# Graph layer with layer norm: order of the slots' work on ScalarE and VectorE, bias of 38 pairs added in PSUM, more masks on VectorE

## The chip, the cores and the metric

One core of one Trainium2 chip runs the whole kernel. The metric is the time of one execution in microseconds (us) on the device; less is better. TensorE is called PE in the profile, VectorE DVE, ScalarE ACT, GpSimd POOL, and SyncE, which issues most transfers, SP.

## What is computed

```python
hx = jnp.einsum('ni,rio->rno', x, weight)      # x: 50000 x 256, weight: 8 x 256 x 256
msg = hx[edge_type, src]                       # 12500 edges, dst sorted
agg = jax.ops.segment_sum(msg, dst, num_segments=50000)
node_repr = agg * 0.5 ** 0.5 + h_bias + (x @ loop_weight) * 0.5 ** 0.5
out = _layernorm(x + node_repr, axis=-1)       # eps 1e-5
```

Every node gets a matrix product, a bias and a layer norm. Nodes with incoming edges get the sum of their messages as well, before the norm. The identity and the factor are folded into the loop weight, and each weight's row mean is taken out of it, so that the mean of the output is zero and only the variance is needed.

## The kernel before

The work is a list of 266 numbered **slots** that `schedule` writes down. A slot `m` (a main pair) handles two tiles of 128 nodes, a slot `g` (a message pair) two tiles of 128 edges that share a relation. Up to two slots away from each other, all engines walk through the same list.

What happens to the pair of slot q:

- PE `turn(q)` (L1157) transposes the two 128x256 tiles into the PSUM bank `xt_ps[q % 2]`. It is issued in slot q - 2, and waits until `low(q-2)` has read that bank.
- ACT `copy_xt(q)` (L1013) rounds the bank to `xt_high`. DVE `low(q)` (L789) subtracts that from the bank and leaves the rest in `xt_low`.
- PE `multiply(q)` puts the product into one of the banks `y_ps`: for a main pair first a matmul of ones with the rows `bias_rows` over 512 columns (L1180), which writes the bias into the bank, then 12 matmuls of 256 columns (L1189: high by low, low by high, high by high, two halves of the input, two tiles). A message pair has no bias matmul; its weights lie at an offset that PE loads into registers from `w_offset` at the end of the slot ahead.
- A main pair then needs DVE `take_stats` (L796), after its block of two pairs `aggregate` (L810, L813), ACT `deviation` (a square root, L1037), DVE `reciprocals` (L827), ACT `norm` (L1051), which frees the bank, and SP's store. A message pair needs ACT `move_message` (L1066) and two scatters by POOL (L573).

The list has five stages. **Start-up**, slots 0 to 17: the edges are sorted by relation by one-hot masks and matmuls. There are 14 groups of 7 edge columns. For each, DVE `build_sort` makes three masks (L756, L758, L761) for PE's `sort_group` (L1229). For PE's `flag_group` (L1223), which finds the nodes without edges, ACT makes `column_of` (L1018) and someone the masks of `lane_mask`: DVE those of groups 0 to 3 (`build_lanes`, L730) and POOL those of the other ten (L602), 7 for each, as `POOL_LANES = 4` says. Between them run the products of the first 18 pairs, which are stored unnormed and are fetched again and normed later (`held`). **Slots 18 to 21** split the relation weights. **The message stage**, slots 22 to 152, mixes 53 message pairs with 78 main pairs, most often `m m g` and now and then `m m g g`. After seven more main pairs comes **the fix stage**, slots 160 to 248: a main pair and a *fix* each. A fix takes 128 messages in the order of their destination, builds with DVE a mask of equal keys (`same_keys`, L838, from a table `keys` that SP loads in 12 pieces of 512 KB), multiplies on PE (L1214), copies one row to the next fix by ACT (`carry`, L1074), adds the node's raw row (DVE L845), and norms it (DVE L850, L855, L862, L867, ACT L1079, L1085, per group of four) between a gather and a scatter by POOL (L590, L595). **The tail** has the last 11 fixes and no main pairs.

What stands in one iteration of the slot loop, before the change: ACT does `deviation`, `deviation_held`, `fix_deviation`, then `copy_xt(s+2)`, `carry`, `norm`, `move_message`, `norm_held` and `fix_norm`. DVE does `reciprocals`, `reciprocals_held`, `fix_reciprocals`, then `low(s+2)`, `take_stats`, `fix_shifts`, `aggregate` and the fix's work. Each engine works through its own list in order; a wait holds up all that follows on that engine.

Of the kernel before, what the change touches and what calls it, by code (L numbers as in the profile page):

```python
# [7 lines left out]
ALU = mybir.AluOpType  # L8
# [7 lines left out]
P = 128  # L16
# [19 lines left out]
POOL_LANES = 4  # L36
# [29 lines left out]
def gnn_layernorm_kernel(nc, x, src, dst, rel, weight, bias, loop_weight, out):  # L66
# [71 lines left out]
    key_table = nc.dram_tensor("key_table", (FTP, P), F32).ap()  # L138
    padded_dst = nc.dram_tensor("padded_dst", (KEYS,), I32).ap()

    with ExitStack() as ctx:
# [20 lines left out]
        keys = sb("keys", [P, 2, UNIT, P], F32)  # L162
# [11 lines left out]
        row_key = sb("row_key", [P, FTP], F32)  # L174
        w_offset = sb("w_offset", [1, MTP], I32)
# [27 lines left out]
        lane_of = keys[:, :, :, :].rearrange("p a b d -> p (a b d)")[:, 0:GROUP * P].bitcast(F16).rearrange("p (c l) -> p c l", l=P)  # L203
# [39 lines left out]
        key_row = placed[:, 0:P]  # L243
# [35 lines left out]
        w_ready = sem("w_ready")  # L279
        scale_made = sem("scale_made")  # L280
# [28 lines left out]
        keys_loaded = [sem(f"keys_loaded{i}") for i in range(2)]  # L309
        key_rows_ready = sem("key_rows_ready")  # L310
        key_table_out = sem("key_table_out")
# [18 lines left out]
        own_keys_loaded = sem("own_keys_loaded")  # L330
# [13 lines left out]
        masks_built = sem("masks_built")  # L344
        edge_key_ready = sem("edge_key_ready")
        repair_chain = sem("repair_chain")
        chunk_used = sem("chunk_used")

# [48 lines left out]
        def at_slot(s):  # L397
            return slots[s] if 0 <= s < len(slots) else ("-", None, ())

# [31 lines left out]
        def _(sp):  # L431
# [44 lines left out]
            def load_keys(u):  # L476
                size = min(UNIT, FTP - u * UNIT)
                sp.dma_start(keys[:, u % 2, 0:size, :].rearrange("p t k -> p (t k)"),
                             key_table[u * UNIT:u * UNIT + size, :].rearrange("t k -> (t k)").partition_broadcast(P)).then_inc(keys_loaded[u % 2], 16)
# [4 lines left out]
            for s in range(len(slots) + STORE_LATE):  # L484
# [13 lines left out]
                if s == LISTS_AT + 4:  # L498
                    sp.wait_ge(key_rows_ready, 1)
                    sp.dma_start(key_table, key_row[0:FTP, :]).then_inc(key_table_out, 16)  # L500
                if s == LISTS_AT + 10:
                    sp.wait_ge(key_table_out, 16)
                    for u in range(2):
                        load_keys(u)
# [9 lines left out]
                for f in fs:  # L514
# [3 lines left out]
                    if f % UNIT == UNIT - 1 and f // UNIT + 2 < UNITS:  # L518
                        sp.wait_ge(same_built, f + 1)
                        load_keys(f // UNIT + 2)  # L520
# [791 lines left out]
```

## Time and profile before

| | |
|---|---|
| median of 3 runs | 727.04 us (724.49 to 727.18) |
| profiled execution | 727.0 us, of which 725.0 us are the span of the trace |
| busy share of the span | PE 88%, DVE 77%, ACT 66%, POOL 71% |
| mean granted PE clock | 0.955 |
| bytes moved | 182.68 MB, mean 252 GB/s |

The profiled execution is at the median. A busy share is a mean over stages; so the stages are read apart, by the number of transposes that PE has done in a stretch (four per slot) and by what ended the waits there.

### The profile page before, as it was taken

Reading aid. Unit: us, or ns where it says so; the run is one execution under the profiler, and the core shown is the slowest. Engines: PE = TensorE matmul, PEld = TensorE weight load, DVE = VectorE, ACT = ScalarE, POOL = GpSimd, SP = SyncE. Lnnn points to the kernel's source line nnn. Section 1 sums busy time; section 2 is a strip of 40 time slices with the busy share of each in tenths; the row PEclk is TensorE's granted clock in tenths of the full one; section 3 lists DMA queues with packets and bytes.
Section 4 is the critical chain, followed back from the end, with each engine's and each line's share of the span. In section 5 each row is a group of like instructions: output and inputs, shape, how many; then the busy total and the mean of one; then the engine's idle time right before and its main releaser. Section 6 shows DMA issues by size and latency. Waiting matters only on the chain. (4 is left out here: it accounts for less than half of the span.)

```text
span 725.0 us, 15648 instructions
## 1 busy us (share of the span) xinstructions
PE 637.4 (88%) x4510; PEld 567.9 (78%) x4510; DVE 555.3 (77%) x1825; ACT 476.1 (66%) x1140; POOL 514.3 (71%) x496
## 2 busy tenths in 40 slices
PE   1998786998999899999999999999999999999440
PEld 1776566998999899999999998888787888888310
DVE  5999568676777676666666799889898999999650
ACT  3599256567676667656565667777777777777640
POOL 4999996777777777777776604667676667677573
PEclk9999799999999999999999999999999999999755
DMA  5633125798898897877777799889999999997621
GB/s 177 216 116 117 51 81 172 238 341 307 313 313 291 306 312 280 274 261 242 234 250 244 222 296 301 296 278 335 320 319 301 323 336 331 328 333 267 216 97 43
DMA packets 69953, 182.68 MB, mean 252 GB/s; under 512 B 12730, under 2 KB 28512, under 8 KB 69871
## 3 DMA queue, kind: packets, MB, share of 16 engines
q1 hardware_dynamic: 49727, 133.52, 54.7%
q0 software_dynamic: 19584, 47.23, 20.2%
q10 hardware_dynamic: 560, 0.92, 0.4%
q8 instruction: 41, 0.67, 0.4%
q14 instruction: 41, 0.34, 0.1%
HBM read 104.98 MB, written 82.97 MB: 259 GB/s over the span
## 5 line engine op out<-in xcount | busy, mean ns | idle before, releaser
L789 DVE TENSOR_TENSOR xt_low<-xt_ps,xt_high 128x512 fp32r<-128x512 f32 x231 | 158.3, 686 | 90.6 <-ACT xt_high L1013 89.5
L1189 PE MATMUL y_ps<-w_high,xt_high 128*128 128x256 f32 x712 | 201.7, 283 | 0.0
L1189 PE MATMUL y_ps<-w_high,xt_low 128*128 128x256 f32 x712 | 201.4, 283 | 0.0
L1189 PE MATMUL y_ps<-w_low,xt_high 128*128 128x256 f32 x712 | 201.3, 283 | 0.0
L595 POOL DMA_INDIRECT out_rows<-y_fix,fix_at x99 | 99.2, 1002 | 82.1 <-ACT y_fix L1085 61.4
L1013 ACT ACTIVATE xt_high<-xt_ps 128x512 fp32r<-128x512 f32 x231 | 136.1, 590 | 27.8 <-PE xt_ps L1157 27.4
L1051 ACT ACTIVATE y_out<-y_ps,rstd 128x256 f32<-128x256 f32 x356 | 147.5, 469 | 0.2 <-DVE rstd L827 0.2
L1157 PE MATMUL xt_ps<-ident,x_in 128*128 128x128 f32 (+1 forms) x784 | 121.3, 279 | 23.6 <-DMA x_in<-in_x 7.5
L1189 PEld LDWEIGHTS y_ps<-w_high,xt_low 128*128 128x128 f32 x712 | 135.9, 191 | 7.8
L1189 PEld LDWEIGHTS y_ps<-w_low,xt_high 128*128 128x128 f32 x712 | 136.4, 192 | 0.6
L566 POOL DMA_INDIRECT gathered<-in_x,src_at x105 | 110.1, 1049 | 37.2 <-issue 27.1
L1189 PEld LDWEIGHTS y_ps<-w_high,xt_high 128*128 128x128 f32 x712 | 136.2, 191 | 0.0
L796 DVE BATCH_NORM_STATS2 stats<-y_ps 128x6 f32<-128x256 f32 x356 | 133.9, 418 | 0.0
L573 POOL DMA_INDIRECT message_rows<-message_out,edge_at x105 | 106.5, 1014 | 36.4 <-issue 30.8
L590 POOL DMA_INDIRECT y_fix<-out_rows,fix_at x99 | 100.7, 1017 | 35.4 <-issue 34.8
L1157 PEld LDWEIGHTS xt_ps<-ident,x_in 128*128 128x128 f32 (+1 forms) x784 | 93.2, 144 | 28.9 <-issue 19.4
L1180 PE MATMUL y_ps<-bias_rows,ones_r 128*128 128x512 f32 x196 | 99.1, 506 | 0.8 <-ACT y_out L1051 0.7
L1037 ACT ACTIVATE std<-masked,eps 128x4 f32<-128x4 f32 x89 | 26.3, 296 | 110.1 <-DVE masked L813 104.9
L1214 PE MATMUL y_ps<-message_in,same 128*128 128x256 f32 x198 | 69.5, 435 | 23.5 <-ACT message_in L1074 20.9
L1085 ACT ACTIVATE y_fix<-y_fix,fix_shift,fix_rstd 128x256 f32<-128x256 f32 x99 | 53.5, 590 | 20.9 <-DVE fix_shift L867 20.9
L1189 PE MATMUL y_ps<-w_rel_low,xt_high 128*128 x212 | 64.7, 305 | 2.7 <-DVE w_rel_low L783 2.7
L1214 PEld LDWEIGHTS y_ps<-message_in,same 128*128 128x128 f32 x198 | 31.6, 201 | 41.2 <-issue 39.2
(166 smaller groups left out, 1060.1 us busy)
## 6 DMA issues: line engine op xcount, KB each, us to landing
out_rows<-y_out SPq DMA_DIRECT2D x97, 512.0 KB
x_in<-in_x SPq DMA_DIRECT2D x96, 512.0 KB, 5.3
message_in<-message_rows SPq DMA_DIRECT2D x99, 128.0 KB, 5.0
keys<-key_table SPq DMA_DIRECT2D x12, 512.0 KB, 7.2
column_of<-out_rows SPq DMA_DIRECT2D x9, 512.0 KB, 7.0
out_rows<-column_of SPq DMA_DIRECT2D x9, 512.0 KB, 4.3
w_rel<-in_L_gnn_weight SPq DMA_DIRECT2D x1, 2048.0 KB, 11.0
gathered<-in_x,src_at POOLq DMA_INDIRECT x105
```

What stands on the lines that cost most here:

```text
L566: nc.gpsimd.indirect_dma_start(gathered[:, c % (2 * ROWS_RING), :], None, x, bass.IndirectOffsetOnAxis(ap=src_at[:, c:c + 1], axis=0), bou ...
L573: nc.gpsimd.indirect_dma_start(message_rows, bass.IndirectOffsetOnAxis(ap=edge_at[:, c:c + 1], axis=0), message_out[:, c % (2 * OUT_RING), ...
L590: nc.gpsimd.indirect_dma_start(y_fix[:, i % FIX_RING, :], None, out[0:rows, :], bass.IndirectOffsetOnAxis(ap=fix_at[:, i:i + 1], axis=0), ...
L595: nc.gpsimd.indirect_dma_start(out, bass.IndirectOffsetOnAxis(ap=fix_at[:, i:i + 1], axis=0), y_fix[:, i % FIX_RING, :], None, bounds_chec ...
L789: nc.vector.tensor_tensor(xt_low[:, q % XT_RING, :], xt_ps[q % 2][:, :], xt_high[:, q % XT_RING, :].bitcast(F32), ALU.subtract).then_inc(l ...
L796: last = nc.vector.bn_stats(stats[:, ln_slot(b), 2 * (m % 2) + t, :], product_tile(m_at[m], t))
L1013: nc.scalar.activation(to, xt_ps[q % 2][:, :], ACT.Copy).then_inc(copied, 1)
L1051: last = nc.scalar.activation(y_tile(m, t), product_tile(m_at[m], t), ACT.Copy, scale=rstd[:, ln_slot(b), i:i + 1])
L1157: last = nc.tensor.transpose(xt_ps[q % 2][:, at_column:at_column + parts], rows[t][:, k * P:(k + 1) * P], ident[0:parts, 0:parts])
L1180: nc.tensor.matmul(y_ps[bank[q]][:, :], ones_r[:, :], bias_rows[:, :], start=True, stop=False)
L1189: return nc.tensor.matmul(to, xt[:, at_row:at_row + P], w, start=start, stop=stop)
L1214: nc.tensor.matmul(f_tile(i), same[:, i % WINDOW_RING, :], message_in[:, i % WINDOW_RING, :], start=True, stop=True).then_inc(f_product, 1)
```

## The change

1. **Order in a slot.** ACT does `copy_xt(s+2)` ahead of the three square roots, and DVE `low(s+2)` ahead of the three reciprocals.
2. **Bias.** For each main pair between the first and the last message slot that has a message slot right behind it (38 pairs, all the second of a block) PE leaves the bias matmul out, and DVE adds `bias_b` to the bank (`add_bias`, 128x512, read and written in PSUM) ahead of the statistics.
3. **Masks.** `POOL_LANES` is 6: DVE makes the masks of groups 4 and 5 too, and POOL those of groups 6 to 13.
4. **Flag groups in start-up.** `flag_group(k)` stands at step k for each k; before, the groups from 11 on came one, two and three steps later.
5. **Setup on DVE.** The zero fill of `bias_rows` and the cast to `ones_r` go ahead of the wait for the edge types. `w_high` and `w_low` are made after the edge lists, around `low(18)` and `low(19)`, and PE waits for them in slot 18.
6. **Ranks for keys.** The table that `same` is built from holds the rank of a destination in its window in 16 bits, not the key in 32: three more small instructions on DVE, one more transpose on PE, and pieces of 256 KB in place of 512 KB.

```diff
-POOL_LANES = 4
+POOL_LANES = 6
...
-        keys = sb("keys", [P, 2, UNIT, P], F32)
+        ranks = sb("ranks", [P, 2, UNIT, P], F16)
...
+        BIAS_BY_DVE = [n for n in sorted(m_at) if g_at[0] < m_at[n] < g_at[MPAIRS - 1] and at_slot(m_at[n] + 1)[0] == "g"]
+        bias_number = {n: i + 1 for i, n in enumerate(BIAS_BY_DVE)}
...
-                for group in range(GROUPS):
-                    if k == group + max(0, group - 10):
-                        step_f(group)
+                if 0 <= k < GROUPS:
+                    step_f(k)
...
+            nc.vector.tensor_copy(bias_rows[:, :], zero[:, :])
+            nc.vector.tensor_copy(ones_r[:, :], ones[:, :])
+
             dve.wait_ge(rel_in, 32)
...
-            nc.vector.tensor_copy(bias_rows[:, :], zero[:, :])
-            nc.vector.tensor_copy(ones_r[:, :], ones[:, :])
...
-            link(nc.vector.tensor_copy(w_high[:, :], w_main[:, :]))
...
-            nc.vector.tensor_tensor(w_low[:, :], w_main[:, :], w_high[:, :].bitcast(F32), ALU.subtract).then_inc(w_ready, 1)
...
+            def add_bias(m):
+                if m not in bias_number:
+                    return
+                dve.wait_ge(product, m_at[m] + 1)
+                y = y_ps[bank[m_at[m]]][:, :].rearrange("p (t d) -> p t d", t=2)
+                nc.vector.tensor_tensor(y, y, bias_b[:, :].unsqueeze(1).broadcast_to([P, 2, D]), ALU.add).then_inc(biased, 1)
+
             def take_stats(m):
...
-                dve.wait_ge(product, m_at[m] + 1)
+                if m in bias_number:
+                    dve.wait_ge(biased, bias_number[m])
+                else:
+                    dve.wait_ge(product, m_at[m] + 1)
...
-                nc.vector.tensor_scalar(same[:, i % WINDOW_RING, :], keys[:, (i // UNIT) % 2, i % UNIT, :], row_key[:, i:i + 1], None, ALU.is_equal).then_inc(same_built, 1)
+                nc.vector.tensor_scalar(same[:, i % WINDOW_RING, :], ranks[:, (i // UNIT) % 2, i % UNIT, :], row_rank[:, i:i + 1], None, ALU.is_equal).then_inc(same_built, 1)
...
+            nc.vector.tensor_copy(w_high[:, :], w_main[:, :]).then_inc(w_split, 1)
             low(HOLD)
             low(HOLD + 1)
+            dve.wait_ge(w_split, 1)
+            nc.vector.tensor_tensor(w_low[:, :], w_main[:, :], w_high[:, :].bitcast(F32), ALU.subtract).then_inc(w_split, 1)
...
+                low(s + 2)
                 if s - 2 in block_end and s - 2 >= HOLD:
                     reciprocals(block_end[s - 2])
...
-                low(s + 2)
+                if kind_before == "m" and s > HOLD:
+                    add_bias(before)
...
+                copy_xt(s + 2)
                 if s - 2 in block_end and s - 2 >= HOLD:
                     deviation(block_end[s - 2])
...
-                copy_xt(s + 2)
...
-                if kind == "m":
+                alone = kind == "g" or n in bias_number
+                if not alone:
                     nc.tensor.matmul(y_ps[bank[q]][:, :], ones_r[:, :], bias_rows[:, :], start=True, stop=False)
```

How the rows move. First DVE in the message stage, before (`xt_low` is `low`, `stats` with `mean_var` and `masked` are `take_stats` and `aggregate`, `rstd` is `reciprocals`):

```order
L827 RECIPROCAL rstd<-std 128x4
L789 TENSOR_TENSOR xt_low<-xt_ps,xt_high 128x512 x2
L796 BN_STATS stats<-y_ps 128x6 x2
L789 TENSOR_TENSOR xt_low<-xt_ps,xt_high 128x512
L796 BN_STATS stats<-y_ps 128x6 x2
L810 BN_AGGR mean_var<-stats 128x2 x4
L813 TENSOR_TENSOR masked<-mean_var,no_edge 128x4
```

and with the change:

```order
L794 TENSOR_TENSOR xt_low<-xt_ps,xt_high 128x512
L842 RECIPROCAL rstd<-std 128x4
L794 TENSOR_TENSOR xt_low<-xt_ps,xt_high 128x512
L811 BN_STATS stats<-y_ps 128x6 x2
L794 TENSOR_TENSOR xt_low<-xt_ps,xt_high 128x512
L801 TENSOR_TENSOR y_ps<-y_ps,bias_b 128x512
L811 BN_STATS stats<-y_ps 128x6 x2
L825 BN_AGGR mean_var<-stats 128x2 x4
L828 TENSOR_TENSOR masked<-mean_var,no_edge 128x4
```

The reciprocal has moved behind the subtraction, and the add in PSUM stands ahead of the statistics of the block's second pair. Next ACT in the fix stage, before (`std` is the square root, `message_in` the carried row, `y_out` the norm):

```order
L1037 ACTIVATE std<-masked,eps 128x4
L1013 ACTIVATE xt_high<-xt_ps 128x512
L1074 ACTIVATE message_in<-y_ps 1x256
L1051 ACTIVATE y_out<-y_ps,rstd 128x256 x2
L1013 ACTIVATE xt_high<-xt_ps 128x512
```

and with the change (`y_fix` is `fix_norm`):

```order
L1037 ACTIVATE xt_high<-xt_ps 128x512
L1061 ACTIVATE std<-masked,eps 128x4
L1098 ACTIVATE message_in<-y_ps 1x256
L1075 ACTIVATE y_out<-y_ps,rstd 128x256 x2
L1109 ACTIVATE y_fix<-y_fix,fix_shift,fix_rstd 128x256 x2
L1037 ACTIVATE xt_high<-xt_ps 128x512
```

The copy no longer stands behind the square root, and still stands behind the norms of the slot ahead. Last DVE in start-up with the change, where before the third and fourth L735 weren't there (it was L730, twice):

```order
L761 TENSOR_TENSOR gathered<-work 128x742
L763 TENSOR_TENSOR ranks<-work 128x896
L766 TENSOR_TENSOR gathered<-gathered,work 128x2226
L735 TENSOR_SCALAR y_fix<-work 128x128 x7
L761 TENSOR_TENSOR gathered<-work 128x742
```

Seven lane masks follow each of the first four sort builds.

## Rows read from the trace of the kernel before

**Rows 1.** PE's transposes by stretch: busy us (count), granted clock, DMA share, GB/s

```profile
160.00:300.00 140.00, 39.45 (x260) 29.26 (x260) 1.00 0.88 304
300.00:402.00 102.00, 29.61 (x198) 22.62 (x199) 1.00 0.74 239
...
443.00:566.00 123.00, 25.06 (x168) 19.42 (x168) 1.00 0.93 307
566.00:668.00 102.00, 21.01 (x142) 16.09 (x140) 1.00 0.95 321
```

**Rows 2.** Busy us by stretch: PE, PE loads, DVE, ACT, POOL; clock, DMA

```profile
160.00:300.00 140.00, 132.97 (x1074) 128.58 (x1075) 99.93 (x343) 94.05 (x226) 106.64 (x105) 1.00 0.88 304
...
443.00:566.00 123.00, 120.22 (x795) 99.55 (x796) 110.40 (x436) 93.43 (x240) 84.78 (x84) 1.00 0.93 307
566.00:668.00 102.00, 96.22 (x677) 85.64 (x675) 95.55 (x376) 76.80 (x204) 69.64 (x69) 1.00 0.95 321
```

**Rows 3.** Timeline of PE in the message stage: start us, us

```profile
329.12 0.60 PE L1157 MATMUL xt_ps<-ident,x_in 128*128 128x128 f32 x4
...
331.23 0.60 PE L1157 MATMUL xt_ps<-ident,x_in 128*128 128x128 f32 x4
...
333.11 0.60 PE L1157 MATMUL xt_ps<-ident,gathered 128*128 128x128 f32 x4
```

**Rows 4.** Waits from 140 to 400 us: total us, times, longest

```profile
ACT std L1037 <- DVE masked L813: 72.5, 37, 2.7
DVE xt_low L789 <- ACT xt_high L1013: 65.4, 100, 1.8
...
PEld xt_ps L1157 <- issue: 12.1, 19, 1.4
```

**Rows 5.** Costliest groups: count, busy us, mean ns, idle us before them

```profile
L789 DVE TENSOR_TENSOR xt_low<-xt_ps,xt_high 128x512 fp32r<-128x512 f32 x231 | 158.3, 686 | 90.6 <-ACT xt_high L1013 89.5
L838 DVE TENSOR_SCALAR same<-keys,row_key 128x128 f32<-128x128 f32 x99 | 28.7, 291 | 0.0
...
L730 DVE TENSOR_SCALAR y_fix<-work 128x128 f16<-128x128 f16 x28 | 5.1, 272 | 0.0
```

**Rows 6.** Waits in the fix stage, 460 to 560 us

```profile
DVE xt_low L789 <- ACT xt_high L1013: 9.7, 18, 0.8
ACT fix_std L1079 <- DVE fix_mean_var L855: 9.2, 8, 1.2
```

**Rows 7.** The same, 560 to 660 us

```profile
DVE xt_low L789 <- ACT xt_high L1013: 5.8, 24, 0.7
```

**Rows 8.** Timeline of DVE and ACT in one fix slot

```profile
509.72 0.66 DVE L789 TENSOR_TENSOR xt_low<-xt_ps,xt_high 128x512 fp32r<-128x512 f32 x1
...
511.15 1.09 ACT L1085 ACTIVATE y_fix<-y_fix,fix_shift,fix_rstd 128x256 f32<-128x256 f32 x2 [0.53 <-DVE fix_shift L867]
...
512.15 0.58 ACT L1013 ACTIVATE xt_high<-xt_ps 128x512 fp32r<-128x512 f32 x1
```

**Rows 9.** POOL's lane masks by stretch: busy us (count), clock, DMA

```profile
60.00:76.00 16.00, 16.00 (x7) 0.90 0.35 117
76.00:84.80 8.80, 8.80 (x15) 0.60 0.00 0
```

**Rows 10.** Timeline of start-up: DVE, and PE where it waits

```profile
63.47 1.01 DVE L756 TENSOR_TENSOR gathered<-work 128x742 f16<-128x742 f16 x1
...
67.88 0.92 DVE L756 TENSOR_TENSOR gathered<-work 128x742 f16<-128x742 f16 x1
...
77.31 0.49 PE L1223 MATMUL y_ps<-column_of,y_fix 128*128 128x394 f16 x1 [7.41 <-POOL message_in L602]
...
83.66 1.12 PE L1229 MATMUL y_ps<-gathered,keys 128*128 128x318 f16 x7
...
109.60 0.49 DVE L771 CAST work<-y_ps 128x318 int32<-128x318 f32 x1 [6.91 <-PE y_ps L1229]
```

**Rows 11.** Timeline: POOL's last scatter

```profile
713.64 0.99 POOL L595 DMA_INDIRECT out_rows<-y_fix,fix_at  x1 [0.30 <-issue]
```

More of the change, by code:

```diff
@@ L202, in gnn_layernorm_kernel @@
         FIELDS = 3
-        lane_of = keys[:, :, :, :].rearrange("p a b d -> p (a b d)")[:, 0:GROUP * P].bitcast(F16).rearrange("p (c l) -> p c l", l=P)
+        lane_of = ranks[:, :, :, :].rearrange("p a b d -> p (a b d)")[:, 0:2 * GROUP * P].rearrange("p (c l) -> p c l", l=P)
         sort_space = gathered[:, :, :].rearrange("p a d -> p (a d)").bitcast(F16)
@@ L279, in gnn_layernorm_kernel @@
         w_ready = sem("w_ready")
+        w_split = sem("w_split")
         scale_made = sem("scale_made")
@@ L308, in gnn_layernorm_kernel @@
         message_loaded = [sem(f"message_loaded{i}") for i in range(WINDOW_RING)]
-        keys_loaded = [sem(f"keys_loaded{i}") for i in range(2)]
-        key_rows_ready = sem("key_rows_ready")
-        key_table_out = sem("key_table_out")
+        ranks_loaded = [sem(f"ranks_loaded{i}") for i in range(2)]
+        rank_rows_ready = sem("rank_rows_ready")
+        rank_table_out = sem("rank_table_out")
         same_built = sem("same_built")
@@ L347, in gnn_layernorm_kernel, with at_slot @@
         chunk_used = sem("chunk_used")
+        def at_slot(s):
+            return slots[s] if 0 <= s < len(slots) else ("-", None, ())
+        BIAS_BY_DVE = [n for n in sorted(m_at) if g_at[0] < m_at[n] < g_at[MPAIRS - 1] and at_slot(m_at[n] + 1)[0] == "g"]
+        bias_number = {n: i + 1 for i, n in enumerate(BIAS_BY_DVE)}
         def wait(eng, s, value):
@@ L475, in _, with load_ranks @@
             after = bass.AP(tensor=padded_dst.tensor, offset=1, ap=[[RUN, FTP], [1, P]])
-            def load_keys(u):
+            def load_ranks(u):
                 size = min(UNIT, FTP - u * UNIT)
-                sp.dma_start(keys[:, u % 2, 0:size, :].rearrange("p t k -> p (t k)"),
-                             key_table[u * UNIT:u * UNIT + size, :].rearrange("t k -> (t k)").partition_broadcast(P)).then_inc(keys_loaded[u % 2], 16)
+                sp.dma_start(ranks[:, u % 2, 0:size, :].rearrange("p t k -> p (t k)"),
+                             rank_table[u * UNIT:u * UNIT + size, :].rearrange("t k -> (t k)").partition_broadcast(P)).then_inc(ranks_loaded[u % 2], 16)
             def load_window(i):
@@ L936, in _ @@
                     for i in range(3):
-                        same_keys(i)
+                        same_ranks(i)
                 for f in fs:
                     if f + 3 < FT:
-                        same_keys(f + 3)
+                        same_ranks(f + 3)
                 if s in late_at:
@@ L1169, in multiply @@
             def multiply(q, offsets):
-                kind = slots[q][0]
+                kind, n, _ = slots[q]
                 held = q < HOLD
@@ L1191, in multiply @@
                     for k in range(KT):
-                        first, end = kind == "g" and k == 0, k == KT - 1 and (kind == "g" or t == 1)
+                        first, end = alone and k == 0, k == KT - 1 and (alone or t == 1)
                         high, low = xt_high[:, q % XT_RING, :], xt_low[:, q % XT_RING, :]
@@ L1249, in _ @@
                 turn(s + 2)
+                if s == HOLD:
+                    pe.wait_ge(w_split, 2)
                 if fs:
```

43 lines of the change are left out of this document (25 added, 18 removed).

## The prediction

> **What bounds the kernel now.** I first counted PE's transposes by stretch, four to a slot, to get the time of a slot in each stage [rows 1]. From 160 to 300 us there are 260, so 65 slots at 2.15 us; from 300 to 402 us 198, so 49.5 slots at 2.06 us; from 443 to 566 us 42 slots at 2.93 us; from 566 to 668 us 35.5 slots at 2.87 us. Then I read what PE needs if nothing holds it. Turns follow each other at 329.12, 331.23 and 333.11 us [rows 3]: 2.11 us for a slot with the bias matmul, 1.88 us for a message slot, which has the same 12 products and none. So the bias matmul is worth 0.23 us of PE. With 53 message slots to 78 main ones the mean is 2.02 us, and the message stage loses 140 - 65 x 2.02 = 8.7 us before 300 us and 102 - 49.5 x 2.02 = 2.0 us after it: **PE bounds this stage**, with 10.7 us of stalls in it.
>
> The waits of the message stage come next [rows 4]. ACT stands 72.5 us in front of its square root until DVE has `masked`, 37 times. `copy_xt` is queued behind that, so DVE waits 65.4 us for `xt_high`. Little of it reaches PE as a named wait. What PE shows is 12.1 us in front of transposes for which the profile names no releaser. In the timeline they stand mostly where two message slots follow each other: PE loads the weight offsets into registers there, and I read the stall as a load that is hidden only if PE's instruction stream is ahead of its array. A late `low` takes that lead away. This is a reading, not a row.
>
> In the fix stage PE would need 2.11 us and a fix matmul, and has slots of 2.9. The busy shares [rows 2] say that **DVE bounds it**: 110.4 of 123 us, then 95.6 of 102. Its idle time is the wait for `xt_high`, 9.7 us in the first 100 us read and 5.8 us in the next [rows 6, 7]. Two loops make it. In one, `copy_xt` stands behind the fix's square root, which waits for DVE's aggregate (9.2 us, 8 times, [rows 6]). In the other [rows 8] DVE's `low` at 509.72 is followed by statistics and the shift, ACT norms two fix tiles from 511.15, and only then copies, at 512.15; the next `low` waits for that.
>
> Start-up is bound in turns by DVE's sort builds, 67.88 - 63.47 = 4.4 us each [rows 10], by ACT at a similar pace, and by POOL's lane masks. PE waits 7.4 us for POOL at 77.3 us [rows 10].
>
> **The change part by part.**
>
> *Bias.* 38 matmuls go from PE: 38 x 0.23 = 8.7 us where PE bounds. DVE gets 38 adds of 128x512. No row has an add that writes PSUM; the nearest is `low`, same shape, one operand in PSUM, 686 ns [rows 5]. I take 0.69 us. Below it could hardly be, since the elements are as many; above, I take twice the row, 1.4 us. That is 26 us on DVE in 278 us. It was busy for 99.9 of 140 us, 71% [rows 2], and comes to 81%; the cover is its idle time. The add also lies between product and statistics, so the square root and the norm come 0.7 us later; a bank has six slots to come back, so PE doesn't see it. I count 8 of the 8.7 us. Ends: 4 and 8.7.
>
> *Order, message stage.* The copy no longer waits for `masked`. Of the 10.7 us of stalls I count 5 back: the lead of the instruction stream grows, but the slots that lose their bias matmul stand right ahead of message slots, and give the stream 0.23 us less. Ends: 0 and 10.7.
>
> *Order, fix stage.* The loop through the square root goes. The loop through the two norms stays, as `copy_xt(s+3)` still stands behind `fix_norm` of the slot ahead. The late stretch has only that second loop, 5.8 us of waits, and runs at 2.87 us; I expect the early one to come to it: 42 slots x (2.93 - 2.87) = 2.5 us, which I round to 3 with the smaller items below. Upper end: all of DVE's idle time, (123 - 110.4) + (102 - 95.6) = 19 us. Lower end: the reciprocals now stand between `low` and the shift. Should they lengthen the second loop by some 0.15 us without leaving the slot before it, that is 22 groups x 0.15 = -3 us.
>
> *Ranks.* `same` reads 16 bits and writes 32. With both at 32 bits it takes 291 ns, a 16-bit mask of that shape 272 ns [rows 5]: at most 99 x 0.02 = 2 us, in the 3 above. Pieces of half the size take 33 KB from a slot that moves some 900 (321 GB/s x 2.87 us, [rows 1]). The DMA share is 0.95, but nothing in the fix stage's waits names a load, so this is worth nothing. The three instructions for the ranks cost 0.5 us in slots 22 to 25, where DVE is the late one.
>
> *Start-up.* DVE gets 14 more lane masks, 5.1 / 28 x 14 = 2.6 us [rows 5]. The two fills moved ahead fall into a wait for a load, and `w_high` and `w_low` move behind the lists: some 1.7 us earlier start, 1.2 us paid back after the lists. POOL has 56 masks in place of 70. What do they cost? While DVE builds, 7 masks take 16 us; while it idles, 15 take 8.8 us [rows 9]. At the first rate (1.57 masks per build) POOL has some 46 masks by 91 us, when DVE has made its 13th build and must wait for PE; the 49th, which `flag_group(12)` needs, comes at 92.6 us. PE is there at 83 and waits. After the wait at 77.3 us PE took 6.4 us to the next sort group at 83.7 [rows 10], for a flag group and a pair at the lower clock (0.60 of full speed in this stretch, [rows 9]). From there I walk: sort 11 and flag 13 by 101.2, pair, sort 12, pair, sort 13 done by 108. Before, DVE reads the sorted list at 109.6 us [rows 10]. So 1.6 us less, 1.2 paid back: **+0.5 us**, which the 0.5 us for the ranks eat. Ends: 6 us less (the 49th mask at 88) and 4 us more (at 96).
>
> The Trainium skill (SBUF — State Buffer, "SBUF: two separate sides") says that VectorE and GpSimd share one pair of ports as an exclusive lock, which one holds for a whole instruction while the other blocks. The two rates agree with it. It speaks against the part of the change that leaves 56 masks with GpSimd while VectorE gets more to build.
>
> *Tail.* From the end of the last stretch at 668 us [rows 1] to POOL's last scatter at 713.6 us [rows 11] the order is that of POOL's queue and the last store; the change touches no step of it that bounds. With what follows to the end of the span it stays 57 us long.
>
> **Sum.** Bias 8, stalls 5, fix stage 3, start-up and ranks 0: 16 us from the profiled execution's 727.0, which stands at the median of 727.04: **711 us**.
>
> **The rivals.**
>
> A. *Only the bias counts.* The stalls ahead of message slots are not from late copies. For it: no row names their releaser. Against: they are 8.7 us while ACT is late and 2.0 us after. Then 727 - 8 - 3 = 716 us, or 719 should the missing matmul deepen them. Chance 0.25.
>
> B. *DVE's idle time in the fix stage goes wholly*, since ACT gets ahead of DVE by a slot and both loops open. For it: ACT is busy for only 93 of 123 us. Against: the late stretch. Then 727 - 13 - 19 = 695 us. Chance 0.12.
>
> C. *The masks aren't held up*, as POOL runs at the 0.6 us of its free stretch more often than I count. Then PE's 9 us wait at step 12 goes, of which the pace of the builds leaves 8: 703 us. For it: POOL's spans are rough. Against: both rates are plain [rows 9]. Chance 0.10.
>
> D. *Slower: DVE becomes the bound of the message stage.* The add, the statistics and the aggregate stand between two `low`s. If these 2 us make the next `low` later than the turn that needs its bank, each of the 38 blocks costs PE the add's 0.7 us or more, and the add at 1.4 us costs 53 us on DVE: 38 x (0.7 to 1.4 us) = 27 to 53 us against 8.7. At the lower one: 727 + 27 - 8.7 - 3 = 742 us. It decides from a DVE share of about 0.95; I reckon with 0.81. Chance 0.04.
>
> E. *No change to speak of*: start-up loses 4 us (the 49th mask at 96 us), the stalls stay, the bias gives 4: 727 + 4 - 4 - 3 = 724 us. Chance 0.07.
>
> The forecast keeps 0.42.
>
> **How the numbers follow.** The forecast's own bounds are 703 to 718. The range goes to 697 for C and the better half of B, and to 722 for A with its deeper stalls: D, E and the rest of B are out, some 2 in 10. Less than 0.5% (3.6 us) can't be told from no change here, so faster means below 723.4: the forecast, A, B, C and little of E: 0.88. Within 0.5%: 0.08. Slower: 0.04.
>
> **What the changed profile would show.** The bias group on PE has 158 instructions, not 196, and DVE has 38 adds of about 0.69 us. ACT's wait for `masked` no longer stands ahead of `copy_xt`, and DVE's 65 us for `xt_high` from 140 to 400 us fall under 40. From the 26th slot to the 153rd PE needs 13 us less. The early fix slots run at 2.87 us, not 2.93. DVE reads the sorted list at 108 us, give or take 3, after one long wait of PE for POOL near 92 us. The forecast is wrong if the fix stage falls to 2.75 us a slot, if start-up moves by over 4 us, or if DVE is busy for over 95% of the message stage.

## The result, and the profile after

| | before | after |
|---|---|---|
| median | 726.59 us (724.49 to 727.18, 4 runs) | 735.53 us (735.17 to 736.82, 4 runs) |
| ratio | | 1.0139, 95% interval 1.0121 to 1.0156 |
| span of the profiled execution | 725.0 us | 734.1 us |
| busy share PE, DVE, ACT, POOL | 88, 77, 66, 71% | 85, 78, 66, 68% |

The kernel got slower by 1.4%; the forecast was 711.0 us, and the range ended at 722. To see where the time went, I cut both spans behind the same four turns (the 29th, the 153rd, the 162nd and the last); the counts of transposes between them show that the same slots are compared. Kernel before, PE's transposes by stretch (busy us and count, PE and its loads, granted clock, DMA share, GB/s):

```profile
139.66:401.84 262.18, 74.93 (x496) 56.30 (x497) 1.00 0.83 280
401.84:421.11 19.27, 5.40 (x36) 4.15 (x37) 1.00 0.84 275
421.11:668.67 247.56, 51.48 (x344) 39.67 (x345) 1.00 0.94 312
```

The changed kernel, same view, same turns:

```profile
135.50:412.50 277.00, 75.88 (x496) 54.59 (x496) 1.00 0.80 265
412.50:433.57 21.07, 5.46 (x36) 4.13 (x37) 1.00 0.73 228
433.57:678.09 244.52, 51.46 (x344) 39.66 (x345) 1.00 0.94 307
```

| stretch (change in us) | forecast | measured |
|---|---|---|
| up to the 29th turn | 0 | -4.2 |
| message stage, 124 slots | -13 | +14.8 |
| nine slots to the fix stage | 0 | +1.8 |
| fix stage, 86 slots | -3 | -3.0 |
| tail | 0 | -0.3 |

Sum: +9.1 us, as the spans have it (734.1 - 725.0). The message stage alone is off by 28 us, and to the wrong side; start-up is 4.2 us better than forecast, and nine slots 1.8 us worse. The changed kernel in the stretches of [rows 2], PE, PE loads, DVE, ACT, POOL:

```profile
160.00:300.00 140.00, 122.46 (x985) 116.57 (x984) 101.94 (x344) 89.99 (x215) 100.85 (x99) 1.00 0.85 285
300.00:402.00 102.00, 95.05 (x778) 91.87 (x777) 67.77 (x203) 60.52 (x139) 73.02 (x72) 1.00 0.73 237
```

Every engine but DVE does less per time there than before, and DVE is busy for 101.94 of 140 us, 73%, where I had reckoned with 81%. No engine looks like a bound. The waits from 140 to 400 us, against [rows 4]:

```profile
DVE xt_low L794 <- ACT xt_high L1037: 71.2, 44, 2.7
ACT std L1061 <- DVE masked L828: 59.3, 33, 2.0
PEld xt_ps L1181 <- issue: 34.0, 44, 1.6
...
PE xt_ps L1181 <- DVE xt_low L794: 23.6, 36, 1.4
...
ACT y_out L1075 <- DVE rstd L842: 17.1, 34, 1.0
```

ACT still waits 59.3 us for DVE (72.5 before), although the copy no longer stands behind the square root of its slot, and DVE 71.2 us for ACT (65.4 before). PE waits 23.6 us for DVE's `low` by name (1.3 before), and 34.0 us without a name (12.1 before). Two engines that wait for each other by turns are a **ring**: a closed chain of steps, each of which starts when the one ahead of it ends, so that the sum of the steps is the time of one round. The timeline of one block shows it closed. ACT in the changed kernel (start us, us; in brackets the idle time ahead and what ended it):

```profile
329.79 0.30 ACT L1061 ACTIVATE std<-masked,eps 128x4 f32<-128x4 f32 x1 [1.80 <-DVE masked L828]
330.47 0.84 ACT L1075 ACTIVATE y_out<-y_ps,rstd 128x256 f32<-128x256 f32 x2 [0.39 <-DVE rstd L842]
331.20 0.60 ACT L1090 ACTIVATE message_out<-y_ps 128x512 f32<-128x512 f32 x1
331.68 0.61 ACT L1037 ACTIVATE xt_high<-xt_ps 128x512 fp32r<-128x512 f32 x1
...
336.39 0.30 ACT L1061 ACTIVATE std<-masked,eps 128x4 f32<-128x4 f32 x1 [1.97 <-DVE masked L828]
```

DVE in the same block:

```profile
332.32 0.69 DVE L794 TENSOR_TENSOR xt_low<-xt_ps,xt_high 128x512 fp32r<-128x512 f32 x1 [1.88 <-ACT xt_high L1037]
332.92 0.75 DVE L811 BATCH_NORM_STATS2 stats<-y_ps 128x6 f32<-128x256 f32 x2
333.59 0.68 DVE L794 TENSOR_TENSOR xt_low<-xt_ps,xt_high 128x512 fp32r<-128x512 f32 x1
334.18 0.69 DVE L801 TENSOR_TENSOR y_ps<-y_ps,bias_b 128x512 f32<-128x512 f32 x1
334.98 0.76 DVE L811 BATCH_NORM_STATS2 stats<-y_ps 128x6 f32<-128x256 f32 x2
335.77 0.38 DVE L825 BATCH_NORM_AGGREGATE mean_var<-stats 128x2 f32<-128x6 f32 x4
336.19 0.16 DVE L828 TENSOR_TENSOR masked<-mean_var,no_edge 128x4 f32<-128x4 f32 x1
```

From one square root to the next (329.79 to 336.39 us) it goes: std, norm at 330.47, move 331.20, copy 331.68, low 332.32, statistics 332.92, low 333.59, **add 334.18**, statistics 334.98, aggregate 335.77, masked 336.19, std. Between std and norm lies a step of DVE too: the `rstd` that the norm waits for stands behind a `low`. None of the steps has time over. The add takes 0.80 us of it (334.18 to 334.98), so 6.60 us with it would be 5.80 without; that is an estimate from these rows. PE needs 2.11 + 2.11 + 1.88 = 6.10 us for these three slots [rows 3], 5.87 without one bias matmul. Before, two square roots of such a block stood at PE's pace, 6.09 us apart:

```profile
320.32 0.30 ACT L1037 ACTIVATE std<-masked,eps 128x4 f32<-128x4 f32 x1 [2.04 <-DVE masked L813]
...
323.77 0.60 ACT L1013 ACTIVATE xt_high<-xt_ps 128x512 fp32r<-128x512 f32 x1 [0.23 <-PE xt_ps L1157]
...
326.41 0.30 ACT L1037 ACTIVATE std<-masked,eps 128x4 f32<-128x4 f32 x1 [2.04 <-DVE masked L813]
```

The only idle time that PE gave this loop was the 0.23 us in front of the copy. So the ring had 0.3 us to spare, and was asked for 0.8: 38 x 0.5 = 19 us, as an estimate from one block. The other blocks bear it out: by the starts of PE's transposes the median of the 25 blocks `m m g` is 6.10 us before and 6.61 after, that of the 13 blocks `m m g g` 8.33 and 8.66. That is the theory of the experiments; its rival is that VectorE's total work, or the bank written in PSUM, costs the time.

The small terms. The add is as long as forecast, `same` with ranks as long as before (293 ns against 291, [rows 5]), and there are 38 and 14 more operations:

```profile
L853 DVE TENSOR_SCALAR same<-ranks,row_rank 128x128 f32<-128x128 f16 x99 | 28.9, 293 | 0.0
L801 DVE TENSOR_TENSOR y_ps<-y_ps,bias_b 128x512 f32<-128x512 f32 x38 | 26.2, 690 | 0.0
L735 DVE TENSOR_SCALAR y_fix<-work 128x128 f16<-128x128 f16 x42 | 7.7, 273 | 0.0
```

The Trainium skill (VectorE: DVE Perf Modes, TRN2 errata) gives (N + 151) / 0.96 ns for an fp32 `tensor_tensor` add, 691 ns at N = 512. The 690 ns of this add, which reads and writes PSUM, agree.

Start-up, against [rows 10]: one long wait of PE for a mask, to 91.79 us (forecast 92.6), and the sorted list read at 106.90 us (forecast 108, before 109.60):

```profile
91.79 2.46 PE L1248 MATMUL y_ps<-column_of,message_in 128*128 128x394 f16 x7 [7.69 <-POOL message_in L608]
...
106.90 0.49 DVE L776 CAST work<-y_ps 128x318 int32<-128x318 f32 x1 [3.42 <-PE y_ps L1254]
```

The wait costs more than its length. The seven flag matmuls behind it take 2.46 us, the seven at 79.40 us, ahead of it, 1.34 us. The granted clock is 1.00 from 60 to 84 us and 0.59 from 92 to 98 us: most of those 6 us ran at the lower of the two levels, 1.2 GHz.

### The profile page after: what moved, and what is told of

Its sections match the earlier page's. It is cut to its first block and busy times, and to the rows that moved or that the text cites. A ratio compares the mean times of both kernels' runs of the same rounds, so it can differ in the third digit from the quotient of the medians.

```text
span 734.1 us, 15617 instructions
## 1 busy us (share of the span) xinstructions
PE 622.5 (85%) x4473; PEld 557.6 (76%) x4473; DVE 571.3 (78%) x1881; ACT 481.5 (66%) x1140; POOL 501.9 (68%) x482
## 5 line engine op out<-in xcount | busy, mean ns | idle before, releaser
L1214 PE MATMUL y_ps<-w_low,xt_high 128*128 128x256 f32 x712 | 204.5, 287 | 0.0
L1037 ACT ACTIVATE xt_high<-xt_ps 128x512 fp32r<-128x512 f32 x231 | 138.5, 605 | 47.7 <-PE xt_ps L1181 47.3
L1181 PEld LDWEIGHTS xt_ps<-ident,x_in 128*128 128x128 f32 (+1 forms) x784 | 90.3, 142 | 47.2 <-issue 39.4
L1205 PE MATMUL y_ps<-bias_rows,ones_r 128*128 128x512 f32 x158 | 81.9, 518 | 15.9 <-ACT y_out L1075 14.0
L1239 PE MATMUL y_ps<-message_in,same 128*128 128x256 f32 x198 | 65.8, 416 | 15.4 <-ACT message_in L1098 12.1
L608 POOL TENSOR_SCALAR message_in<-work 128x128 f16<-128x128 f16 x32 | 65.1, 2051 | 0.0
L1214 PE MATMUL y_ps<-w_rel_high,xt_high 128*128 x212 | 59.8, 282 | 0.0
```

The costliest lines, as they stand in the source:

```text
L1037: nc.scalar.activation(to, xt_ps[q % 2][:, :], ACT.Copy).then_inc(copied, 1)
L1181: last = nc.tensor.transpose(xt_ps[q % 2][:, at_column:at_column + parts], rows[t][:, k * P:(k + 1) * P], ident[0:parts, 0:parts])
L1205: nc.tensor.matmul(y_ps[bank[q]][:, :], ones_r[:, :], bias_rows[:, :], start=True, stop=False)
L1214: return nc.tensor.matmul(to, xt[:, at_row:at_row + P], w, start=start, stop=stop)
L1239: nc.tensor.matmul(f_tile(i), same[:, i % WINDOW_RING, :], message_in[:, i % WINDOW_RING, :], start=True, stop=True).then_inc(f_product, 1)
```

## Experiments

All are the changed kernel with one to three edits. Ratios are to the kernel before, run beside them (medians 725.2 to 726.0 us), with 95% intervals. Where the time of a stage is given, it is cut at the turns of the section above.

**No bias by VectorE.**

```diff
-        BIAS_BY_DVE = [n for n in sorted(m_at) if ...]
+        BIAS_BY_DVE = []
```

> The changed kernel with the list of pairs whose bias VectorE adds made empty: every main pair has its bias matmul again, the rest of the change stays. Theory B (the add itself costs: it lengthens the way from product to masked, on which ScalarE's square root and all behind it wait): the message stage loses its 10 to 14 us against the kernel before, the total falls to 718 to 724 us. Theory O (the order costs: reciprocals behind the subtraction make the norm late, so the next copy and subtraction late): 38 bias matmuls of 0.23 us come back and the stalls stay, 734 to 742 us.

717.16 us, 0.9877 [0.9842, 0.9913]. The bias part alone cost 18.4 us; the rest of the change is a gain of 1.2%.

**Old order on both engines, adds kept.**

```diff
-                low(s + 2)           # DVE, ahead of the reciprocals
+                low(s + 2)           # behind them
-                copy_xt(s + 2)       # ACT, ahead of the square roots
+                copy_xt(s + 2)       # behind them
```

> The changed kernel with the old order in a slot on both engines: square roots ahead of copy_xt, reciprocals ahead of low. The adds in PSUM stay. Theory B: ScalarE's copy now stands behind the wait for masked, which the add makes 0.7 us later: as slow as the changed kernel or slower, 733 to 745 us. Theory O: start-up's 4 us and the bias's 8 us are kept, 714 to 720 us.

743.18 us, 1.0234 [1.0199, 1.0269]. That is 7.7 us more than the changed kernel: with the adds in place, the copy behind the square root costs still more.

**Neither adds nor new order** (both edits above; start-up and ranks are left).

> The changed kernel with neither the adds nor the new order: only the masks, the flag groups, the setup and the ranks differ from the kernel before. Both theories: start-up is 4 us shorter and the rest as before, 722 to 724 us. If the ranks of 16 bits cost or gain in the fix stage, that shows here as a difference from 0.996 of the kernel before.

722.45 us, 0.9960 [0.9943, 0.9977]. Against the last: 20.7 us for the adds. Start-up and ranks gain 3.6 us by themselves (1.7 to 4.1 us by the interval).

**Old order on DVE alone**, adds kept (the first half of the second edit).

> The changed kernel with the old order on VectorE alone (reciprocals ahead of low); ScalarE copies first, and the adds stay. Theory O, as it puts the fault on the reciprocals: the 17.9 us that the norm waits for them between 140 and 400 us go, 716 to 722 us. Theory B: little moves, 731 to 738 us; a wait of low for the square root takes its place.

725.80 us, 1.0004 [0.9991, 1.0017]. 9.7 us less than the changed kernel, 5.4 of them in the message stage (271.6 us against 277.0), 1.0 in the nine slots and 3.8 in the fix stage (240.8 against 244.5). With `low` ahead of the reciprocal, `rstd` comes 0.6 us later and the norm starts 0.39 us late (the row at 330.47), a part of the ring too; with the reciprocal first the norm waits 0.25 us, and in the same block the ring is 6.46 us long (square roots at 325.72 and 332.18 us), not 6.60. 38 x 0.14 = 5.3 us. And 17.4 us less than with the old order on both: **the copy first is the good half of the order, `low` first the bad one.**

**The same without adds.**

> The changed kernel without the adds and with the old order on VectorE alone, ScalarE's copy first. Theory R (ring): in the message stage a block of two main pairs and a message pair closes a ring from the square root over norm, copy, subtraction, statistics back to the square root, with 0.2 to 0.3 us to spare before the change; the add of 0.69 us lies in it, and so does the reciprocal that stands behind the subtraction. Then this kernel is the fastest so far: e1_no_bias less the 3 to 4 us that the old order on VectorE gives in the fix stage, 711 to 715 us. Rival (the order on VectorE matters only together with the adds): 717 us like e1_no_bias.

714.72 us, 0.9854 [0.9825, 0.9882]. The adds cost 11.1 us here, 0.29 each. By the ring it is 0.36 us each (6.46 - 6.10), so 14 us: less than with `low` first, as measured, but the size fits only roughly.

**The 38 biases left out altogether**: neither matmul nor add, so that those rows lack the bias.

```diff
             def add_bias(m):
-                if m not in bias_number:
-                    return
-                dve.wait_ge(product, m_at[m] + 1)
...
+                return
```

> The changed kernel with neither the bias matmul nor the add for the 38 pairs: their bias is left out of the result. It gives the price of the matmul alone against e1_no_bias, and of the add alone against the changed kernel. Theory R: PE is 38 x 0.23 = 8.8 us shorter where it bounds, but the ring of 5.9 us per block is then as long as PE's 5.85, so 4 to 8.8 us less than e1_no_bias, 708 to 713 us, and the add costs 38 x 0.69 = 26 us less what PE hid. Rival (leaving the matmul out starves PE's instruction stream ahead of message slots): 717 us or more.

717.10 us, 0.9883 [0.9857, 0.9910], against 717.16 with the matmuls. So 38 matmuls less on PE bring nothing, and the whole 18.4 us are the adds'. That contradicts "PE bounds this stage". POOL's timeline in this run shows what else may bound it:

```profile
304.86 1.03 POOL L572 DMA_INDIRECT gathered<-in_x,src_at  x1 [0.30 <-issue]
306.19 1.02 POOL L579 DMA_INDIRECT message_rows<-message_out,edge_at  x1 [0.30 <-issue]
307.52 1.00 POOL L579 DMA_INDIRECT message_rows<-message_out,edge_at  x1 [0.31 <-issue]
308.83 1.05 POOL L572 DMA_INDIRECT gathered<-in_x,src_at  x1 [0.31 <-issue]
```

An indirect DMA every 1.33 us, four to a pair, with no wait but the 0.3 us of issue. The kernel before has 105 of them in 140 us [rows 2], again 1.33 us each: a busy share of 76% that was a nearly full queue.

**Adds on the first pair of the block**, DVE's order as before.

```diff
+        BIAS_BY_DVE = [n - 1 for n in sorted(m_at) if ...]
```

> As e4_dve_old (ScalarE's copy first, old order on VectorE), with the adds on the first main pair of a block in place of the second. Theory R as to the add's place: the first pair's statistics are due a slot earlier, and VectorE waits for a copy there, so part of the 0.69 us is hidden: 716 to 723 us against 725.8. Rival (VectorE has no gap between the two subtractions, so the first pair's add delays the ring as much): 725 to 728 us.

725.64 us, 0.9997 [0.9986, 1.0009]; 725.80 on the second pair. No difference. It fits that the first pair's statistics lie on the ring as well (the row at 332.92); the forecast that part of the add would be hidden there failed.

**Four groups of masks on VectorE**, else as "neither".

```diff
-POOL_LANES = 6
+POOL_LANES = 4
```

> As e3_neither (no adds, old order), with the masks of only four groups on VectorE as before, so GpSimd makes 70. If the masks make start-up shorter: the last masks come at 105 us or later again, 726 to 728 us. If the flag groups' order and the setup make it shorter: 722 to 724 us as e3_neither.

730.74 us, 1.0072 [1.0044, 1.0101]: two groups are worth 8.3 us, and the other edits of start-up and the ranks lose some 4.7. From 40 to 120 us PE waits 14.8 us for POOL's masks, 8.0 and 6.2 the longest; the kernel before, with as many masks on POOL, waits 9.9 us (7.4 and 2.5). Its later flag groups gave POOL time for the last masks. That would be the 4.7 us, but no run has that edit alone at four groups.

**Three indirect DMAs per pair.** From the seventh pair on the second gather is a plain load by SyncE, so those messages come from other rows than the reference's.

```diff
             def gather(j):
-                for t in message_tiles(j):
+                for t in pool_tiles(j):          # one tile from the seventh pair on
...
+                    sp.wait_ge(turned, s + 1)
+                    sp.dma_start(gathered[:, c % (2 * ROWS_RING), :], x[0:P, :]).then_inc(plain_rows[n % ROWS_RING], 16)
```

With the matmuls on PE and no adds:

> The changed kernel without the adds (all bias matmuls back on PE), and with the second gather of each message pair, from the seventh pair on, made a plain load of the first 128 rows of x, issued by SyncE. Those messages are computed from other rows than the reference's; the bytes moved are the same. Theory P (POOL's queue bounds the message stage when the ring of ACT and DVE does not: four indirect DMAs per pair at 1.33 us make 5.33 us, and from 160 to 300 us the kernel before runs at exactly that): POOL needs 4.0 us per pair now, so the stage falls from 259 us (29th to 153rd turn) to what PE needs, 124 slots x 2.02 = 251 us; with the run without adds at 717, this one comes to about 709. Rival (PE's own stalls bound the stage, POOL only follows): 717, unchanged, with POOL idle for a quarter of the stage.

717.85 us, 0.9888 [0.9853, 0.9923]: no gain, a miss, although POOL now has time over: it waits 66.9 us for `message_out` from 140 to 400 us, where the kernel with four waits 2.1. With the 38 biases left out:

> As the run before, and the bias of the 38 main pairs left out altogether (neither matmul nor add, so those rows lack the bias). With four indirect DMAs per pair leaving out the 38 matmuls brought nothing (717.1 against 717.2). Theory P: with three, PE is near the bound and the matmuls count: up to 38 x 0.23 = 8.7 us less than the run before, so 701 to 706. Rival (a missing matmul never counts, since the stream of PE's instructions or the ring is what holds it): the same as the run before.

711.48 us, 0.9803 [0.9775, 0.9831]. That is 6.4 us less, not the 8.7 that the matmuls are worth and not 701 to 706; what holds the rest is open. With the adds:

> The changed kernel with its adds, with the same plain loads in place of the second gathers (those messages from other rows than the reference's). If the ring std, norm, copy, low, add, statistics, aggregate, masked, std alone sets the pace at 6.6 us per block, POOL's shorter queue gives nothing: 734 to 736, and POOL's idle time grows. If part of the loss of the changed kernel is POOL's queue restarting late after each block, it gives some of it back: 725 to 732.

736.17 us, 1.0142 [1.0113, 1.0171]. The four runs without adds make a square:

| | four indirect DMAs | three |
|---|---|---|
| 38 matmuls on PE | 717.2 | 717.9 |
| without them | 717.1 | 711.5 |

Neither relief alone brings anything, both together 6 us: **over the message stage as a whole, PE and POOL's queue bound it at the same pace.** With the adds the ring is slower than both, and POOL's relief shows nowhere but in POOL's own waits, which for `message_out` rose from 19.8 to 83.9 us:

```profile
POOL message_rows L587 <- ACT message_out L1098: 83.9, 31, 4.3
```

**A spare add, inside and outside the ring.** No adds of the bias; VectorE does 38 other adds of 128x600 in SBUF that nobody reads.

```diff
+            def spare_add():
+                nc.vector.tensor_tensor(spare[:, :], w_rel[:, 0:600], w_rel[:, 600:1200], ALU.add)
```

One slot after the pair, ahead of `low`:

> The changed kernel without adds (matmuls back on PE, 717.2), and 38 spare adds of 128x600 in SBUF on VectorE, whose result nobody reads, one slot after the block's last main pair, ahead of the low that waits for the copy. VectorE has then at least as much work as in the changed kernel. If the place decides (VectorE waits for xt_high there anyway, 87 us in the message stage of that run): 717 to 721. If the amount of work on VectorE decides: 735 or more.

In the bias add's own place:

> The same 38 spare adds, in the place of the bias add: between low and the statistics of the same pairs. They write no PSUM, and PE keeps its 38 matmuls. If the place decides, the ring gets longer by each add as in the changed kernel: 733 to 738, as that one (735.5), against 717 to 721 outside the ring. If the bank in PSUM, or the later release of it, was what cost the time: near 720.

732.85 us, 1.0098 [1.0081, 1.0115], and 732.20 us, 1.0098 [1.0081, 1.0115]. The second costs 15.0 us, though it writes no PSUM. Its block of the ring:

```profile
326.51 0.30 ACT L1066 ACTIVATE std<-masked,eps 128x4 f32<-128x4 f32 x1 [1.70 <-DVE masked L833]
333.01 0.30 ACT L1066 ACTIVATE std<-masked,eps 128x4 f32<-128x4 f32 x1 [1.86 <-DVE masked L833]
```

6.50 us, where the changed kernel has 6.60: the spare add puts the statistics off by 0.69 us, the bias add by 0.79 (medians of the 38). 38 x 0.1 = 3.8 us is about the 3.4 us by which the bias adds cost more. So what costs is the step in the ring, and the bank in PSUM no more than that tenth. The first run went against my theory as I had put it. Its trace shows that the place was badly chosen:

```profile
229.52 0.16 DVE L833 TENSOR_TENSOR masked<-mean_var,no_edge 128x4 f32<-128x4 f32 x1
229.60 0.83 DVE L806 TENSOR_TENSOR spare<-w_rel 128x600 f32<-128x600 f32 x1
230.35 0.68 DVE L796 TENSOR_TENSOR xt_low<-xt_ps,xt_high 128x512 fp32r<-128x512 f32 x1
230.96 0.16 DVE L847 RECIPROCAL rstd<-std 128x4 f32<-128x4 f32 x1
```

The spare add pushes `low` and with it the reciprocal, and ACT's norm waits for that (43.0 us in all, against 18.4 without spares). So this spare add stands in the ring as well. The place where DVE is idle is one slot later. There I put the same add, and one of twice the width:

```diff
-                if at_slot(s - 2)[0] == "m" and at_slot(s - 2)[1] in SPARE_AT:
+                if at_slot(s - 3)[0] == "m" and at_slot(s - 3)[1] in SPARE_AT:
                     spare_add()
```

> The 38 spare adds of 128x600 again (0.8 us each), now a slot later than in e13: behind the reciprocal and ahead of the low for which VectorE waits 1.2 to 2.7 us. If the place decides: 717 to 720, as without any add, though VectorE does as much as in the runs at 732 and 733. If the amount of work decides: 732 or more, as those.

> The same place with adds of twice the width (128x1200, some 1.45 us). If the place decides: the waits of 2.7 us cover all of one and those of 1.2 us most, so 718 to 725. If the amount of work decides: another 27 us of it on VectorE, 745 or more.

724.26 us, 0.9987 [0.9972, 1.0003], and 735.75 us, 1.0163 [1.0122, 1.0204]. The same add costs 15.0 and 15.7 us at the two places in the ring and 7.1 us outside. So the place decides over more than half, but not over all; 717 to 720 was wrong, and so was 718 to 725. The busy times from 160 to 402 us name the rest. Without spares:

```profile
160.00:300.00 140.00, 135.67 (x1107) 132.28 (x1106) 97.99 (x347) 99.63 (x234) 107.94 (x106) 1.00 0.89 305
300.00:402.00 102.00, 99.41 (x812) 97.10 (x812) 60.85 (x194) 62.73 (x141) 78.19 (x77) 1.00 0.76 244
```

With the double spare add:

```profile
160.00:300.00 140.00, 127.94 (x1033) 123.42 (x1032) 114.07 (x342) 94.19 (x220) 109.81 (x99) 1.00 0.86 291
300.00:402.00 102.00, 94.69 (x770) 91.95 (x768) 74.45 (x199) 59.44 (x133) 80.28 (x72) 1.00 0.69 231
```

POOL has 183 DMAs of 1.017 us without spares, 171 of 1.112 us with the double one (190.09 / 171), and 0.30 us of issue ahead of each: 241 us of 242 both times. Its queue is full in both, and its DMAs have got longer on average. The timeline shows when, DVE first, then POOL:

```profile
226.07 1.40 DVE L806 TENSOR_TENSOR spare<-w_rel 128x1200 f32<-128x1200 f32 x1
```

```profile
225.42 1.05 POOL L574 DMA_INDIRECT gathered<-in_x,src_at  x1 [0.30 <-issue]
226.78 1.58 POOL L574 DMA_INDIRECT gathered<-in_x,src_at  x1 [0.30 <-issue]
```

The gather that starts while the spare add runs takes 1.58 us; the one that had started before it takes 1.05. Over the stage's some 200 DMAs, 0.095 us more each is 19 us, an estimate, and the run is 18.6 us longer. For the single add it is 187.02 / 179 = 1.045 us, so 200 x 0.028 = 5.6 of the 7.1 us. From 140 to 405 us the four traces with spare adds have 60 DMAs of more than 1.1 us, gathers and scatters, and every one of them starts while a spare add runs. With 1.35 us of the add left it takes 1.23 us longer, with 0.69 us left 0.54. The traces of the changed kernel and of the one without spares have no such DMA there. The bias add doesn't do this: the gathers of the changed kernel take 1.023 to 1.052 us, the longest included. It reads one operand from PSUM, the spare add both from SBUF. The Trainium skill (SBUF — State Buffer, Summary: rules for kernel authors) says that when VectorE has two SBUF inputs while a GpSimd operation reads SBUF, the second one to issue is blocked until the first has finished. These rows agree where the DMA comes second. Where it comes first they show nothing of it: the adds that start under a DMA are as long as the others (medians 0.77 us in the run with the add in the ring).

**More masks on VectorE**, on the fastest version so far (DVE's order as before, no adds): seven groups, then eight, then seven with PE's flag groups in the old order.

```diff
-POOL_LANES = 6
+POOL_LANES = 7
```

> The fastest version so far (the changed kernel without adds and with the old order of DVE, 714.7) with seven of the 14 groups of lane masks made by DVE in place of six. From four to six groups the time fell by 8.3 us, 4.1 per group. If POOL's masks still bound start-up: 710 to 711. If DVE's builds bound it by now: 714 to 716, as the seventh group costs DVE 1.3 us.

> The version with seven groups of lane masks on VectorE (705.9) with eight. Four to six gave 8.3 us, six to seven 8.8 us, more than one group's masks should. If POOL still is late: 702 or less. If VectorE's builds are late by now, one more group of masks costs them 1.3 us: 706 to 708.

```diff
-                if 0 <= k < GROUPS:
-                    step_f(k)
+                for group in range(GROUPS):
+                    if k == group + max(0, group - 10):
+                        step_f(group)
```

> The version with seven groups on VectorE (705.9), with PE's flag groups 11 to 13 behind later sort groups as in the kernel before, in place of one at each step. If this order is what cost some 4 us of the start-up in the changed kernel: 702. If the cost was in the setup moved on VectorE, or in PE waiting for the lists: 706, or 709 should the flag groups then end last.

705.89 us, 0.9730 [0.9702, 0.9758]; 707.92 us, 0.9757 [0.9740, 0.9773]; 705.84 us, 0.9725 [0.9709, 0.9742]. The sorted list is read at 98.42 us with seven:

```profile
98.42 0.49 DVE L776 CAST work<-y_ps 128x318 int32<-128x318 f32 x1 [1.76 <-PE y_ps L1254]
```

The seventh group brings 8.8 us, and PE's long wait for masks is gone. With the wait the lower clock went: from 84 to 92 and from 92 to 100 us the granted clock is 1.00 with seven groups, and 0.67 and 0.69 with six. An eighth group costs 2.0 us. The order of the flag groups does nothing at seven. **The version with seven groups, the copy first on ACT alone, and no bias on VectorE beats both kernels, by 2.7% and 4.0%.**

## Why the prediction was wrong

**The bias: a gain of 8 us forecast, a loss of 18.4 measured.** The step that failed is "comes to 81%; the cover is its idle time", and with it "a bank has six slots to come back, so PE doesn't see it": PE sees the add by another bank, the one of its transposes, which `low` gives back (23.6 us of named waits, 1.3 before). The add's length was right (690 ns for my 0.69 us). But DVE's idle time is not where the add is: it lies ahead of `low`, waiting for a copy that itself waits, through norm and square root, for the statistics that the add holds up. I had this loop in front of me: 72.5 us of ACT waiting for `masked` and 65.4 us of DVE waiting for the copy [rows 4]. I read them as slack on both engines. Two such waits for each other are one ring with no slack of its own; what it can spare is only its length against the pace of what bounds, here 5.80 us (an estimate) against 6.10. With the adds it is 6.60 us, and the message stage takes 277.0 us where it takes 259.3 without them.

**The gain of the removed matmuls: 8.7 us forecast (8 counted), 0 measured.** "PE bounds this stage" was half of it. POOL's queue has the same pace. The prediction says nothing of POOL in this stage, and so puts it at nothing without a reason. Its busy 106.64 of 140 us [rows 2] look like room, but each of the 105 DMAs has 0.3 us of issue ahead of it that isn't counted as busy: 106.64 + 105 x 0.30 = 138 us.

**The stalls: 5 us forecast, 3 measured.** Without adds the message stage falls from 262.1 to 259.3 us with the new order (or to 259.7 with DVE's order as before). The order did what it was meant to: ACT's wait for `masked` falls from 72.5 to 17.2 us there. DVE's wait for `xt_high` doesn't fall under 40 us as forecast, it is 87.2. What holds PE's loads at the other stalls stays open. Added up, 18 us for the adds, 8 for the matmuls and 2 for the stalls are the 28 us by which the stage was off.

**Fix stage: 3 forecast, 3.0 measured, and that is luck.** It is the sum of two errors. The stage takes 247.6 us with the old order on both engines, 240.8 with the copy first on ACT alone, and 244.5 with the whole new order (244.7 without adds). So the copy first gains 6.8 us, more than twice the forecast. `low` first costs 3.7 of them: ACT's norm waits 15.4 us for `rstd` from 460 to 560 us, where it waited 0.2. The forecast put that cost at nothing, and at 3 us only in the end of its range. The early slots, too, run at 123 / 44 = 2.80 us, not 2.87.

**Start-up: 0 forecast, 4.2 us less measured**, inside the ends of 6 less and 4 more. The 49th mask came 0.8 us earlier than forecast and the list 1.1 us; the other 3 us lie behind the list, where I had charged 1.2 us for `w_high` and `w_low`, and 0.5 us for ranks, and 1.5 us were gained. Of the other edits, the order of the flag groups is the likely one to cost the 4.7 us seen at four groups (the two waits there); with six groups it wasn't run by itself.

**Tail and ranks:** as forecast, nothing.

**The rivals.** D had the mechanism in its words, the add between two `low`s, and 742 us was nearer than the forecast. Its condition was wrong: I let it decide from a DVE share of 0.95, so gave it 4 in 100. It decides from the ring's slack, at a DVE share of 0.73. Its price of 0.7 us a block is 0.5, and the 8.7 us that it takes off for the matmuls weren't there: that its sum comes near is in part luck.

## What to carry to other kernels

An engine's idle time covers new work only at the place where the idle time is. When A waits for B and B for A, follow the ring once round in the timeline, add up its steps, and compare with the period of what bounds; the difference is all that a step in it may grow, whatever the busy shares say. And count a DMA-issuing queue by its period (here 1.33 us per indirect DMA), not by its busy share, before you credit relief of another engine. A term that comes out right is no proof either: the fix stage's 3 us were a gain of 6.8 and a loss of 3.7.

## What the runs showed of the hardware

- An indirect DMA of 128 rows holds POOL for 1.00 to 1.05 us, with 0.30 us of issue ahead of it even when nothing is waited for: one per 1.33 us, at a busy share of 76%.
- A VectorE add of two SBUF operands lengthens an indirect DMA that starts while it runs, and not one that had started before. Under the add of 1.39 us a gather took 1.58 us, and the longest of that run's 81 took 2.27 us:

```profile
L574 POOL DMA_INDIRECT gathered<-in_x,src_at x81: 1019/1050/2269, 162.2 to 390.3; - x81
```

- An add of 128x512 that reads and writes PSUM with one SBUF operand takes 690 ns, and leaves POOL's gathers at 1.05 us:

```profile
L572 POOL DMA_INDIRECT gathered<-in_x,src_at x81: 1023/1046/1052, 161.1 to 385.5; - x81
```
